# A graph network kernel on one Trainium2 core: the sorting of 20 destination blocks moves from the edge stage into the two weighted dense passes

## The edit

The sorting leaves the edge stage. SORTS gives each of the 20 groups of the two weighted passes one block to sort (block b in group b). PE does half0 behind a group's first dense block and half1 behind its second, and the counting for the next block behind the fifth; DVE does ranks and half0 ahead of the group's `take_sums`, half1 after `finish`, and `sort_runs` of the next block last; ACT stores the halves and, new, stores the slot keys to DRAM (`slots_d`), from where `load_unit` brings them back as bf16. The sorting's tiles move from `stream` to `operand_room`, where `pparts` lay; so the 20 small splits of `dst_half` become two splits of 3200 elements in a row at the head of `edges_dve`, and `load_unit(0)` waits for them. PE's sums use two banks instead of three in these passes, as `ps_half` takes bank 2. PE's loop over the groups is written out. `sort_tables`, the constants of the sorting, moves from the head of the edge stage ahead of L0. The three of five blocks on POOL stay.

```diff
-    SORT_AT = {1: ("runs", 0), 2: ("ranks", 0), 4: ("half0", 0), 5: ("half1", 0), 6: ("runs", 1), 7: ("ranks", 1),
-               8: ("half0", 1), 0: ("half1", -1)}
-    KEYS_AT = {6: 0, 1: -1}
     NORM_STEP = 3
-    FIRST = 1 - CPG
+    SORTS = [range(n * NPE // (2 * GROUPS), (n + 1) * NPE // (2 * GROUPS)) for n in range(2 * GROUPS)]
+    FIRST = -2
...
+    slots_d = dram("sorted_slots", (NPE, P, NPP), BF16)
...
-        run_pack = [in_room(stream, room(3 * (TILES + 1)), 3 * (TILES + 1)) for _ in range(2)]
...
+        slot_key = [in_room(stream, room((NPP + 1) // 2), NPP, BF16) for _ in range(2)]
+        rest_pq = in_room(stream, room(NPP * D), NPP * D).rearrange("p (j d) -> p j d", d=D)
+        at = 0
+        run_pack = [in_room(operand_room, room(3 * (TILES + 1)), 3 * (TILES + 1)) for _ in range(2)]
...
+        hot_pair = in_room(operand_room, room(TCOL * NPP), TCOL * NPP * 2, BF16).rearrange("p (u s t) -> p u s t", s=NPP, t=2)
...
-        ps_half, ps_base = bank(5)[0:Q, 0:P], bank(5)[:, P:P + 2 * NPP]
+        ps_half, ps_base = bank(2)[0:Q, 0:P], bank(5)[:, P:P + 2 * NPP]
...
-        SUM_BANK = [0, 1, 2, 0, 1]
+        SUM_BANK = {WEIGHTS: [0, 1, 0, 1, 0], COUNTS: [0, 1, 2, 0, 1]}
...
+            def load_sort(b):
+
+                start = start_of(PE_BLOCKS[b])
+                if b >= 2:
+                    sp.wait_ge(sort_read, b - 1)
+                sp.dma_start(run_pack[b % 2][:, 0:3 * TILES], packed[bass.ds(start, RUN)]
+                             .rearrange("(p t) v -> p (t v)", t=TILES)).then_inc(sort_in[b % 2], 16)
+                for tile, of in ((run_e, e_run), (run_dst, dst_run)):
+                    run_of(tile[b % 2], of, start).then_inc(sort_in[b % 2], 16)
...
+                for c in range(-2 * CPB, NCH):
...
                 if u == 0:
                     sp.wait_ge(tab_out, 16 * GROUPS)
+                    sp.wait_ge(pparts_rdy, 1)
+                    sp.wait_ge(qparts_rdy, 1)
+                    sp.wait_ge(slot_kept, 16 * NPE)
...
+                    if h == 0 and lo == 0:
+                        if b >= 2:
+                            sp.wait_ge(unit_slots, LAST_SUB[b - 2] + 1)
+                        sp.dma_start(slot_key[b % 2], slots_d[b]).then_inc(slot_in, 16)
...
+                        if k == L1A:
+                            load_sort(0)
                         load_a(k, 0)
-                        if k in (L1B, L3B):
+                        if MATRIX[k] == WEIGHTS:
+                            first = (L1A, L1B).index(k) * GROUPS
+                            for b in SORTS[first + 1]:
+                                load_sort(b)
+                            for g in range(1, GROUPS):
+                                load_a(k, g)
+                                for b in SORTS[first + g + 1] if first + g + 1 < 2 * GROUPS else ():
+                                    load_sort(b)
+                                if k == L1B:
+                                    store_nodes(k, g - 1, mode)
+                            if k == L1B:
+                                store_nodes(k, GROUPS - 1, mode)
...
+            def weights_pass(k):
+
+                first = (L1A, L1B).index(k) * GROUPS
+                for g in range(GROUPS + 1):
+                    m = first + g
+                    sorts = SORTS[m] if g < GROUPS else ()
+                    for b in range(GT):
+                        if g < GROUPS:
+                            if b == 0 and m:
+                                act.wait_ge(sums_turned, m)
+                            act.wait_ge(dense_done, before(LINEAR["linear"], k) * NPP + g * GT + b + 1)
+                            act.copy(sumT[:, b, 0:Q], ps_sum[SUM_BANK[WEIGHTS][b]][:, 0:Q]).then_inc(dense_used, 1)
+                            if (b == 0 or b == 3) and len(sorts) > b // 3:
+                                store_half(sorts[b // 3], 0)
+                                if sorts[b // 3]:
+                                    slot_keys(sorts[b // 3] - 1)
+                        if k == L1B and g:
+                            if b == 0:
+                                root(k, g - 1)
+                            if b == 1:
+                                turned_to_sb(k, g - 1)
+                            if b == 2:
+                                table_to_sb(k, g - 1)
+                        if (b == 1 or b == 4) and len(sorts) > b // 3:
+                            store_half(sorts[b // 3], 1)
+                    if g < GROUPS:
+                        act.drain()
+                        act.sem_inc(sums_sb, 1)
+                if k == L1B:
+                    slot_keys(NPE - 1)
...
-                    used = lin * NPP + b + (-2 if b >= 3 else (3, 4, 2)[b] - b - GT + 1)
+                    if what == WEIGHTS:
+                        used = lin * NPP + (b - 1 if b >= 2 else -b)
...
+            def sort_slots(b):
...
+            def sort_base(b):
...
+            def sort_half(b, h):
...
+            def weights_pass(k):
+
+                first = (L1A, L1B).index(k) * GROUPS
+                if k == L1A:
+                    sort_base(0)
+                for g in range(GROUPS):
+                    sorts = SORTS[first + g]
+                    between = [[] for _ in range(GT)]
+                    for b, step in enumerate(node_steps(k, g, "linear", back=1) if g else ()):
+                        if b == 1:
+                            between[b].append(lambda b=sorts[0]: pe.wait_ge(slot_out, 2 * b))
+                        between[b].append(step)
+                    for at, b in zip((0, 3), sorts):
+                        between[at].append(lambda b=b: sort_half(b, 0))
+                        if b:
+                            between[at].append(lambda b=b: sort_slots(b - 1))
+                        between[at + 1].append(lambda b=b: sort_half(b, 1))
+                    if len(sorts) == 2:
+                        between[2].append(lambda b=sorts[1]: sort_base(b))
+                    if sorts[-1] + 1 < NPE:
+                        between[4].append(lambda b=sorts[-1] + 1: sort_base(b))
+                    dense(k, g, between)
+                for b, step in enumerate(node_steps(k, GROUPS - 1, "linear")):
+                    if b == 1:
+                        pe.wait_ge(slot_out, 2 * (NPE - 1))
+                    step()
+                if k == L1B:
+                    sort_slots(NPE - 1)
...
-                def sort(c):
...
-                    split(v, piece, grp(tab1, g), sq[0:Q], pparts_rdy)
-                v.tensor_tensor(to, ps3(ps_o, 2 * D)[:, :, D:2 * D], row_bc(ROW_B1), ALU.add)
+                v.tensor_tensor(grp(keep, g), ps3(ps_o, 2 * D)[:, :, D:2 * D], row_bc(ROW_B1), ALU.add)
...
-                def sort_runs(b):
...
+            def sort_runs(b):
...
+            def weights_pass(k):
+
+                first = (L1A, L1B).index(k) * GROUPS
+                for g in range(GROUPS + 1):
+                    sorts = SORTS[first + g] if g < GROUPS else ()
+                    for b in sorts[0:1]:
+                        sort_ranks(b)
+                        sort_half(b, 0)
+                    if g:
+                        take_sums(k, g - 1, "linear")
+                        finish(k, g - 1, "linear")
+                    for b in sorts[0:1]:
+                        sort_half(b, 1)
+                    for b in sorts[1:2]:
                         sort_runs(b)
-                    if step == "ranks":
                         sort_ranks(b)
-                    if step == "half0":
                         sort_half(b, 0)
-                    if step == "half1":
+                    if g and k == L1B:
+                        dst_half(g - 1, "linear")
+                    for b in sorts[1:2]:
                         sort_half(b, 1)
+                    if sorts and sorts[-1] + 1 < NPE:
+                        sort_runs(sorts[-1] + 1)
+
+            def edges_dve():
+
+                split(v, [pparts[0:Q, :, i * D:(i + 1) * D] for i in range(3)], tab1[0:Q], rest_pq[0:Q], pparts_rdy)
+                split(v, [qparts[0:Q, :, i * D:(i + 1) * D] for i in range(3)], keep[0:Q], rest_pq[0:Q], qparts_rdy)
...
                         unit_slot_hots(c)
-                    sort(c)
                     if 0 <= c + 1 < NCH:
                         slots_of(c + 1)
...
                     edge_weights()
+                    sort_tables()
...
                 for k in range(PASSES):
+                    if mode == "linear" and k in (L1A, L1B):
+                        if k == L1A:
+                            sort_runs(0)
+                        weights_pass(k)
+                        continue
```

346 lines of the change are left out of this document (154 added, 192 removed).

## The computation

```
x = LN(x + L0(x))      # mean of x[src] per dst, then one linear map
x = LN(x + L1(x))      # two steps of h = norm * segment_sum(w * (norm*h)[src], dst), mean of three
m = relu(concat(h[src], h[dst], e) @ W1 + b1) @ W2 + b2      # L2
x = LN(x + segment_sum(m, dst))
x = LN(x + L3(x))      # two SAGE convolutions, means again
```

## Baseline

| | us |
|---|---|
| three runs, median (lowest, highest) | 4162.81 (4156.55, 4168.34) |
| the profiled execution | 4158.3 |
| its span, first to last instruction | 4156.6 |
| POOL busy, all stages | 1536.7 |
| PE busy, all stages | 2985.5 |
| DVE busy, all stages | 2233.1 |

### Its profile

The page is one execution under the profiler, slowest core; times in us unless marked ns, Lnnn a source line. Parts: engine busy times, 40 slices in busy tenths (PEclk is TensorE's granted clock), DMA queues, the critical chain, the costliest instruction groups (busy, mean ns, idle before and its releaser), DMA issues.

```text
span 4156.6 us, 120148 instructions
## 1 busy us (share of the span) xinstructions
PE 2985.5 (72%) x52730; PEld 2846.4 (68%) x52730; DVE 2233.1 (54%) x3166; ACT 932.3 (22%) x1994; POOL 1536.7 (37%) x1262
## 2 busy tenths in 40 slices
PE   0636999999986777788846565555556546589898
PEld 0636999999976777777845555555455446478898
DVE  8956777676763000122377777667767767511122
ACT  0005777777750000000001111111111111100000
POOL 5477000000000000000068788888888788701100
PEclk9999999999987999999967777777777777789999
DMA  4414777777785999999933333333333323287797
GB/s 122 79 35 150 281 284 284 275 282 280 281 310 207 394 402 404 403 408 402 401 81 91 95 96 89 89 89 92 90 84 104 91 73 102 61 311 291 264 376 316
DMA packets 328356, 890.37 MB, mean 214 GB/s; under 512 B 118404, under 2 KB 193272, under 8 KB 298328
## 3 DMA queue, kind: packets, MB, share of 16 engines
q1 hardware_dynamic: 276520, 835.03, 54.2%
q0 software_dynamic: 44480, 47.34, 5.5%
q10 hardware_dynamic: 6912, 1.68, 0.2%
HBM read 633.94 MB, written 250.60 MB: 213 GB/s over the span
## 4 chain that ended last, share of the span: by engine, by line
PE 34%; POOL 28%; issue 15%; DMA 10%; DVE 8%; DVEq 1%; SPq 1%; ACT 1%; POOLq 1%; ACTq 0%
POOL stream L906 27%; PE ps L1238 13%; DMA stream<-a_weights 9%; PE ps L1281 8%; PE ps L1211 5%; PE ps L1276 5%; POOL stream L884 1%; DVE junk L1547 1%; DMA a_counts<-stream 1%; DVE junk L1625 1%; ACT stream L1016 1%; DVE stream L1610 1%; PE ps L1341 1%; PE ps L1179 1%; SPq L670 0%
## 5 line engine op out<-in xcount | busy, mean ns | idle before, releaser
L906 POOL DMA_INDIRECT stream<-table,stream x990 | 1237.4, 1250 | 1976.6 <-DMA stream<-dst_run 1675.0
L1281 PE MATMUL ps<-stream,node_room 125*64 125x125 f32 x10000 | 596.0, 282 | 147.2 <-DMA stream<-a_weights 133.8
L1281 PEld LDWEIGHTS ps<-stream,node_room 125*64 125x64 f32 x10000 | 573.2, 143 | 166.4 <-issue 126.6
L1238 PE MATMUL ps<-operand_room 64*128 64x50 bf16 (+1 forms) x18750 | 634.8, 221 | 17.5 <-DVE operand_room L1792 7.8
L1238 PEld LDWEIGHTS ps<-operand_room 64*128 64x128 bf16 x18750 | 613.3, 163 | 42.5 <-DVE operand_room L1792 8.4
L1375 PE MATMUL ps<-edge_room,stream 125*128 125x64 bf16 x2970 | 196.0, 241 | 620.9 <-DVE stream L2158 620.9
L1375 PEld LDWEIGHTS ps<-edge_room,stream 125*128 125x128 bf16 x2970 | 185.6, 162 | 630.4 <-DVE stream L2158 481.6
L1016 ACT CAST stream<-ps 128x500 bf16<-128x500 f32 (+2 forms) x700 | 432.1, 634 | 193.5 <-PE ps L1238 161.2
L1016 ACT COPY stream<-ps 128x500 f32<-128x500 f32 (+2 forms) x700 | 423.5, 621 | 0.0
L1276 PE MATMUL ps<-operand_room,stream 125*125 125x192 bf16 x3750 | 321.8, 248 | 4.4 <-POOLq L563 4.4
L1887 DVE COPY total<-ps 125x320 f32<-125x320 f32 x20 | 9.8, 491 | 579.6 <-PE ps L1295 579.6
(11 more groups left out here) (269 smaller groups left out, 3688.4 us busy)
## 6 DMA issues: line engine op xcount, KB each, us to landing
stream<-a_weights SPq DMA_DIRECT2D x100, 3125.0 KB, 14.9
a_weights<-stream SPq DMA_DIRECT2D x500, 312.5 KB
stream<-a_counts SPq DMA_DIRECT2D x100, 1562.5 KB, 8.9
a_counts<-stream SPq DMA_DIRECT2D x500, 156.2 KB
node_room<-sorted_edges SPq DMA_DIRECT2D x120, 352.0 KB
stream<-dst_run SPq DMA_DIRECT2D x30, 1056.0 KB
stream<-table,stream POOLq DMA_INDIRECT x990
node_room<-sorted_edges SPq DMA_DIRECT2D x40, 256.0 KB
```

What stands on the lines that cost most here:

```text
L906: pool.indirect_dma_start(emsg[s][:, t, :], None, tables[L2][:, :], bass.IndirectOffsetOnAxis(src_t[j % 3][:, at:at + 1], 0))\
L1238: ins = pe.matmul(out if step == 0 else out[:, 1:2], low[s][rows_a, :, t], planes[s][rows_a, t // TI, what, :, t % TI], start=step == 0, s ...
L1281: ins = pe.matmul(ps_sum[SUM_BANK[b]][half:half + D, 0:Q], tab_in_of(k)[0:Q, h, :], a[0:Q, h, :], start=h < 2, stop=h >= NPP - 2)
```

## A guess before measuring

The prediction took POOL's 990 gathers to bound the edge stage and waits for slabs the weighted passes. From 4158.3 us, 78 added in the passes, 2 off for earlier index loads and 152 off the edge stage gave 4082; range 4035 to 4140.

## Measured

Change in run time: -1.8%.

| | before | after |
|---|---|---|
| runs, median (lowest, highest), us | 4165.58 (4156.55, 4168.43) | 4089.81 (4086.01, 4091.18) |
| the profiled execution, us | 4158.3 | 4089.4 |
| POOL busy, all stages | 1536.7 | 1390.1 |
| PE busy | 2985.5 | 3001.5 |
| DVE busy | 2233.1 | 2212.6 |

The change makes the kernel faster, by 1.8%: the ratio of the times is 0.982 (95% interval 0.9803 to 0.9838), 76 us of the medians and 69 of the two profiled executions. The forecast was 4082 us, with 4035 to 4140 as its range.

What follows compares the result with a forecast made beforehand.

Steps and rivals of the forecast that it cites:

- Gathers' pace: Edge stage: without sorting on DVE, POOL's 990 gathers lose 158 us less of the 306 lost beside DVE instructions.
- The two big splits: Head of the edge stage: four of ten instructions, subtractions with two SBUF inputs, hold up gathers; 6 us lost, at most 12.
- The edge stage in all: Edge stage: 158 us gained on gathers less 6 lost beside the splits, 152 us saved.
- First gather: Start of the edge stage: near 2178 us, 78 later by the longer weighted passes, 2 earlier without block 0's sorting loads.
- Groups: Weighted passes: a group takes 41.2 us in L1A and 43.6 in L1B, plus 0.3 for handovers.
- All that follows is behind it: Weighted passes: PE waits for DVE's ranks and half0, 13.5 us, and the rest of the group comes after.
- They don't: Weighted passes: PE's waiting, 12 us a group, doesn't hide its 5.3 us of added work, because of where the waits stand.
- Late loads: Rival, weighted passes: the next block's sorting loads land behind slabs and delay counting; 95 us in all, 4185 us; chance 0.07.
- Gathers not held up: Rival, edge stage: these DVE instructions don't hold gathers, the stage stays at 1538 us; 4234 us in all; chance 0.03.
- More hidden: Rival, weighted passes: groups stay near 40 us in L1A and 42 in L1B, 78 becomes 38; 4042 us; chance 0.13.
- DVE's unit loads: Rival, edge stage: DVE's waits for its units bound the stage, only 75 us saved; 4159 us, no change; chance 0.06.

Runs made afterwards that it cites:

- one edit alone: The changed kernel with half0 behind a group's second dense block and half1 behind its fourth: 4056.99 us, ratio to before 0.9738.
- the other +24: The changed kernel with the weighted passes' slabs taking three slots in turn, counted on across groups: 4113.82 us, ratio to before 0.9875.
- both edits: The changed kernel with halves behind the second and fourth dense block and slab slots by threes across groups: 4033.02 us, ratio to before 0.968.
- the fastest kernel: The kernel with both edits, where L1B's store of a group's table rows is issued two groups later instead of one: 4019.72 us, ratio to before 0.964.

## Review

### Why the prediction was right, point by point

- **Gathers' pace.** 990 gathers with 306 us lost beside DVE, of which the prediction gave 158 to the sorting. Measured: 160 us are left, 15.7 of them in the five gathers beside the splits, so the sorting had cost some 161. POOL was to be busy about 1085 us, it is 1092.1. The kernel before without DVE's sorting shows the same by itself, 150 us.
- **The two big splits.** I took 6 us, with 12 as the end, counting the four subtractions alone. The first five gathers last 20.4 us, 15.7 more than 5 x 0.94. For the edge stage this was the worst term. The step that was wrong is "Four of the ten are subtractions with both inputs in SBUF and should hold up gathers": the casts between them, one input and 3200 elements in 1.83 us, do it too, and a subtraction of 3.49 us holds the gather that starts in it until it has ended. The timeline of DVE beside the gather of 2181.14, which ends at 2186.30, 0.12 us after the cast:

```profile
2180.79 3.49 DVE L565 TENSOR_TENSOR stream<-stream,operand_room 125x3200 f32<-125x3200 f32 x1
2184.35 1.83 DVE L567 CAST operand_room<-stream 125x3200 bf16<-125x3200 f32 x1
```

- **The edge stage in all.** 152 us saved were forecast, 145.3 measured. That is some 3 more saved of the sorting and 9.7 more lost beside the splits, and in part luck: the other kernels with this same edge stage have it 7 to 16 us longer.
- **First gather.** Forecast near 2178 us, measured 2177.55: 75.5 later, forecast 78 - 2 = 76. Inside this, the first dense product starts 8.0 us later (6 forecast), since PE waits 7.4 us at the first counting, and the first group is 13 longer (12).
- **Groups.** L1A 41.2 and 0.3 forecast, 41.4 measured. L1B 43.6 and 0.3 forecast, 44.3 measured.
- **Why the groups are so long.** Here the size was right and the reason held only in part. "All that follows is behind it" (DVE's chain) is true, but a slab loop of the same length runs beside it; without DVE's work L1A's groups stay at 41.0. "They don't", said of the waiting that would hide PE's 5.3 us, is too strong: a group is 1.3 longer, so the waiting hides 4. And DVE is not the reason for what shows, as 0.9 of the 1.3 stay without its work. That the one chain gave the right length although the other holds the group as well is luck. In L1B DVE's chain holds 2 us a group of its own.
- **Late loads** (the rival on the slower side). Block b+1's loads landed in time, but by little: DVE waited for them in 19 groups, 197 us in all. In the group of L1A that is shown above, `sort_runs` starts at 1380.58, its two large one-hots end at 1383.95, and PE wants to count at 1386.35. PE waited there only once, before the first group.
- **Gathers not held up.** Fell: the stage is 145 us shorter, and 150 with the instructions left out of the kernel before. **More hidden** fell too, groups being as long as forecast. **DVE's unit loads**: DVE waited for them 205.4 us in 29 waits (193 in 27 before), yet POOL waited for nobody, so they don't bound the stage.

### What to carry to other kernels

Lay the bounding engine's single instructions against the other engines' timelines: a DMA that is twice its shortest beside certain instructions says what to move, even off an engine that nobody waits for. When a group's length is right by one chain, look for a second loop of the same length before removing the first: here one edit alone gave -33 us, the other +24 and both -57, and the next bound was a store in SyncE's queue. And compare two kernels stage by stage: a stage with the same code differed by up to 16 us between them. Where a wait can't be avoided, its place matters, since what stands behind an idle TensorE runs slower.

### What the runs showed of the hardware

- A DVE instruction with two inputs in SBUF holds an indirect DMA of POOL that starts inside it, in float32 and in bf16 alike: the gather ends 0.81 to 0.83 us after the instruction (0.75 after a scan). One that is under way when the instruction begins keeps its 0.94 us, within 0.004 in 74 of 74 beside L2254.
- A one-input copy of float32 (125x1600, 0.99 us) holds even a gather that is under way, until 0.12 us after its own end (89 gathers), and so do the one-input casts of the splits (125x3200, 1.83 us). A one-input reduction (125x1600, 1.81 us) holds none (0.001 us over in 88). I had put it down to the number of inputs.
- Behind a wait of 6.9 us, 33 products in bf16 took 3.78 instead of 2.19 us; behind one of 5.5, a dense product took 7.25 instead of 5.57. The granted clock of the passes was 0.94 with the waits at the one place, 0.90 at the other, and 0.98 where only short ones were left (L1A with both edits, at most 2.6 us).
- Slabs of 3125 KB came at 415 to 416 GB/s over L1A (1302 to 1740 us) of the kernels with both edits, with the 16 DMA engines 99% busy; a group's five need 37.6 to 37.7 us at that pace, and L1A's groups took 38.6 and, in the fastest kernel, 38.3 in the mean.
